# Attention fold turned over to feature rows and brought back by stacked identities, with new PSUM banks and a new instruction order

## Chip, cores and metric

The kernel runs on one core of one Trainium2 chip. The metric is the device time of one launch in microseconds; lower is better. Everything is float32. TensorE (PE) multiplies, VectorE (DVE) and ScalarE (ACT) bring results out of PSUM, GpSimd (POOL) does the inverse square roots by a power, SyncE (SP) issues the DMAs.

## Reference

```python
h = tok(x)                      # 64 clips x 45 tokens: patches of 16 frames, stride 8, x W^T + b, layernorm, gamma, beta
n = layernorm(h)
# linear attention, 8 heads, causal mask, no softmax
qs    = einsum('bti,hij->bhtj', n, Q)
Omega = einsum('bhtj,buj->bhtu', qs, n) * tril
es    = einsum('hij,buj->bhui', E, n)
h = h + einsum('bhtu,bhui->bti', Omega, es)
n = layernorm(h)
# 6 experts of three layers (64, 64, 64), router picks 2 of 6, weights by a softmax of the two
h = h + ffn(n)
```

## Kernel before

The 64 clips go in G = 8 groups of 8 clips (`GC`), taken as GP = 4 pairs of two `side`s. A tile by rows holds one side on partitions 0 to 44 and the other on 64 to 108 (`ROWS` = 109), with D = 64 features along the free axis; a tile by feature holds features on the partitions and the T = 45 tokens of several clips along the free axis.

Nothing is scheduled by a compiler. Each engine has its own list of calls, written by hand, and runs it strictly in that order; semaphores join the lists. A turn of the loop `for g in range(2, G - 1)` (five turns, g = 2 to 6) mixes four groups: tokens of group g + 3 (`x_transposes`, `x_copy`), projection of g + 2 (`y_products`, `y_add`, `y_square`, `y_variance`), attention of g, and router and experts of k = g - 1 together with the output of k - 1. Groups 0, 1 and 7 run in a prologue and an epilogue written out by hand.

Attention of a group, in order: `s_transposes`, `s_feat_copy` (ACT), `qs_products` (u = 0, 1), `qs_copy` (half on ACT, half on DVE), `omega_products` (u = 0, 1), `mask` 0 to 3 (DVE), `z_products` (u = 0, 1), `z_copy` 0 to 3 (ACT, into z_t by feature of two heads), `r_products` (u = 0, 1), `a_add` (DVE).

`r_products` is the fold over heads with E. Its stationary operand is a slice of z_t (128 x 64 or 128 x 45), the moving one is e_t with 65 columns, 64 features and their sum. It gives rows at once, 16 products for each u, accumulated over i in one bank (yb). `a_add` adds it to hbuf. Then `centre_a`, `a_square` (ACT), `a_variance`, rstd (POOL), `normalise_a`, `h_transposes` of the next turn, and the router (`router_hidden`, `rh_relu`, `router_logits`, `add_logits`) and the three expert pairs (`h1_products`, `h1_relu`, `h2_products`, `h2_relu`). The gate of a group is made a turn later on DVE (`make_probs`, `compare`, `pick`, `make_gate`), turned by `gate_transposes`, copied by `gate_t_copy`, spread by `gate_spread`, and meets h2 in `weigh` 0 to 2. `last_biases` and `last_layer` 0 to 2 make the output and `o_add` adds it.

PSUM has 8 banks: ring (0, 1), om (2, 3), zb (4, 5), ob (6, 7; tb and yb). All are used several times a turn, so many waits are there only for a bank to be free. Tokens of group 4 and later are transposed into ob, router results of groups 1 to 5 lie in ring.

PE's list in one turn, before: qs(g, 1), last_layer(g-3, 2), h_transposes(k), omega(g, 0), omega(g, 1), h1(k, 0), h1(k, 1), z(g, 0), z(g, 1), h2(k, 0), h2(k, 1), h1(k, 2), r(g, 0), y(g+2), router_hidden(k), r(g, 1), router_logits(k), h2(k, 2), gate_transposes(k-1), x_transposes(g+3), s_transposes(g+1), gate_spread(k-1, 0 to 2), last_biases(k-1), qs(g+1, 0), last_layer(k-1, 0), last_layer(k-1, 1).

## Time and profile before

| | |
|---|---|
| time, median of 3 runs | 144.93 us (144.9 to 145.53) |
| the profiled execution | 144.59 us, its span 142.8 us |
| granted TensorE clock | 1.00 over the span |
| instructions | 7110, of them 3014 matmuls and 3014 weight loads |

The span is what the hardware profiler saw between the first and the last instruction of the engines; 1.8 us of the profiled execution's time lie around it. Records of matmuls are pipelined and their ends are modelled, so the pace of a run of matmuls is read from its start to the start of what follows, not from the sum of durations. A float32 product is two matmul records and two loads. "issue" is time in which an engine waited for nothing that the profile shows.

### The profile page before, as it was taken

How to read it: one execution, taken by the hardware profiler on the slowest of the kernel's cores; microseconds unless marked ns; L12 is line 12 of the kernel's file. 1: busy time of each engine (PE TensorE's matmuls, PEld its weight loads, DVE VectorE, ACT ScalarE, POOL GpSimd, SP SyncE). 2: the span in 40 equal slices, each digit the busy share in tenths (PEclk: the TensorE clock that was granted, in tenths of full speed). 3: DMA queues.
4: the chain of work that ended last, by engine and by line, in shares of the span. 5: the costliest groups of instructions: out<-in, count | busy, mean ns of one | idle time of the engine just before them, and what ended most of it. 6: DMA issues, size and time to landing. Idle time of an engine off the chain costs nothing.

```text
span 142.8 us, 7110 instructions
## 1 busy us (share of the span) xinstructions
PE 128.9 (90%) x3014; PEld 106.4 (74%) x3014; DVE 94.4 (66%) x296; ACT 72.9 (51%) x209; POOL 48.4 (34%) x74
## 2 busy tenths in 40 slices
PE   5979889979969999999999999998998897999991
PEld 4768778757747778878876887697877785887890
DVE  0668366196438588768867775958695788776831
ACT  1322425435683964396429562775367536823720
POOL 7552805707172426242622354045504200020000
PEclk9999999999999999999999999999999999999999
DMA  4634122310000000120003000100010001000111
GB/s 79 135 78 81 10 53 63 76 34 7 0 7 0 5 0 5 33 57 0 5 18 68 5 5 5 27 5 5 5 26 5 5 2 30 5 0 5 30 30 28
DMA packets 12229, 3.69 MB, mean 26 GB/s; under 512 B 9190, under 2 KB 12198, under 8 KB 12198
## 3 DMA queue, kind: packets, MB, share of 16 engines
q1 hardware_dynamic: 12042, 3.15, 11.1%
q8 instruction: 24, 0.39, 1.2%
q10 hardware_dynamic: 156, 0.10, 0.3%
q14 instruction: 7, 0.06, 0.1%
HBM read 2.50 MB, written 0.74 MB: 23 GB/s over the span
## 4 chain that ended last, share of the span: by engine, by line
PE 67%; DVE 12%; issue 10%; ACT 6%; POOL 3%; DVEq 0%; ACTq 0%; POOLq 0%
PE banks L1132 10%; PE banks L1062 8%; PE banks L1289 8%; PE banks L1087 6%; PE banks L1219 5%; PE banks L1030 5%; DVE omega L719 5%; PE banks L1259 5%; PE banks L1115 4%; PE banks L984 4%; PE banks L1204 3%; POOL st L368 2%; ACT h L528 2%; PE banks L1279 2%; PE banks L1043 2%
## 5 line engine op out<-in xcount | busy, mean ns | idle before, releaser
L368 POOL TENSOR_TENSOR st<-st,minus_half 109x4 f32<-109x4 f32 x24 | 24.1, 1010 | 67.2 <-DVE st L656 67.2
L528 ACT ACTIVATE h<-banks,b_sb 128x180 f32<-128x180 f32 x48 | 16.8, 433 | 3.3 <-PE banks L1219 3.2
L1132 PE MATMUL banks<-e_t,z_t 128*64 128x65 f32 (+1 forms) x512 | 18.4, 222 | 0.0
L512 ACT ACTIVATE h<-banks,b_sb 128x360 f32<-128x360 f32 x24 | 12.5, 555 | 10.9 <-PE banks L1204 10.9
L1132 PEld LDWEIGHTS banks<-e_t,z_t 128*45 128x45 f32 (+1 forms) x512 | 16.4, 129 | 2.2 <-issue 2.0
L719 DVE TENSOR_TENSOR omega<-banks,causal 109x360 f32<-109x360 f32 x32 | 15.6, 526 | 3.6 <-PE banks L1087 3.6
L709 DVE COPY qs<-banks 128x360 f32<-128x360 f32 x16 | 8.5, 529 | 11.4 <-PE banks L1062 11.1
L1289 PE MATMUL banks<-w_w,h2w 64*64 64x64 f32 (+1 forms) x768 | 15.1, 218 | 0.1
L474 ACT COPY qs<-banks 128x360 f32<-128x360 f32 x16 | 7.4, 464 | 15.0 <-PE banks L1062 14.6
L1289 PEld LDWEIGHTS banks<-w_w,h2w 64*64 64x64 f32 (+1 forms) x768 | 14.1, 126 | 0.9 <-issue 0.3
L1115 PE MATMUL banks<-omega,s 45*64 45x180 f32 x256 | 13.6, 323 | 1.3 <-DVE omega L719 0.3
L483 ACT COPY z_t<-banks 128x360 f32<-128x360 f32 x32 | 12.6, 476 | 4.1 <-PE banks L1115 4.1
L1062 PE MATMUL banks<-s_feat,q_w 64*64 64x180 f32 x256 | 13.7, 322 | 0.9 <-issue 0.6
L1087 PE MATMUL banks<-qs,s_feat 64*64 64x180 f32 (+1 forms) x256 | 11.9, 319 | 1.8 <-DVE qs L709 1.1
L817 DVE TENSOR_TENSOR h2w<-banks,h 128x360 f32<-128x360 f32 x24 | 11.9, 526 | 1.8 <-PE banks L1259 1.8
L1219 PE MATMUL banks<-h,w_w 64*64 64x180 f32 x192 | 11.1, 322 | 2.1 <-ACT h L512 1.9
L1115 PEld LDWEIGHTS banks<-omega,s 45*64 45x64 f32 x256 | 8.3, 132 | 4.9 <-DVE omega L719 2.9
L1030 PE MATMUL banks<-tokw_t,x_t 128*64 128x64 f32 (+1 forms) x256 | 10.6, 244 | 0.9 <-ACT x_t L445 0.9
L1087 PEld LDWEIGHTS banks<-qs,s_feat 64*64 64x64 f32 (+1 forms) x256 | 8.5, 125 | 3.6 <-DVE omega L719 1.1
L1030 PEld LDWEIGHTS banks<-tokw_t,x_t 128*64 128x64 f32 (+1 forms) x256 | 9.7, 149 | 1.7 <-ACT x_t L445 1.0
L984 PE MATMUL banks<-ident 128*128 128x128 f32 x46 | 9.4, 356 | 1.7 <-POOL ident L352 1.7
L1062 PEld LDWEIGHTS banks<-s_feat,q_w 64*64 64x64 f32 x256 | 8.8, 132 | 2.5 <-issue 1.9
(113 smaller groups left out, 214.4 us busy)
## 6 DMA issues: line engine op xcount, KB each, us to landing
xin<-in_x_dram SPq DMA_DIRECT2D x16, 64.0 KB
out_dram<-hbuf SPq DMA_DIRECT2D x16, 45.0 KB, 1.7
w_w<-in_L_ffn_expert_w_dram SPq DMA_DIRECT2D x5, 96.0 KB, 2.5
xin<-in_x_dram SPq DMA_DIRECT2D x15, 28.0 KB
q_w<-in_L_attn_Q_dram SPq DMA_DIRECT2D x2, 128.0 KB, 2.9
e_raw<-in_L_attn_E_dram SPq DMA_DIRECT2D x1, 128.0 KB, 2.7
b_raw<-in_L_ffn_expert_b_dram SPq DMA_DIRECT2D x8, 1.5 KB
tokw_raw<-in_L_tok_W_dram ACTq DMA_DIRECT2D x1, 64.0 KB, 2.2
```

The source lines that it names most:

```text
L368: eng.tensor_tensor(st[0:ROWS, 1, :], st[0:ROWS, 0, :], minus_half[0:ROWS, :], ALU.pow).then_inc(done, 1)
L483: eng.copy(z_t[:].rearrange("p h (u k c) t -> p u c k h t", u=2, c=2)[:, u, side], z_bank(k, u, side)[:, 0:N].rearrange("p (k h t) -> p k ...
L528: done = eng.activation(h2[k % 2][:, 2 * e + side, :], h2_bank(k, e, side), ACT.Relu, bias=b2_sb[:, 2 * e + side:2 * e + side + 1])
L719: eng.tensor_tensor(omega[0:ROWS, u, :, j].rearrange("p c h t -> p c (h t)"), banks[0:ROWS, om_first(k, u):om_first(k, u) + 2, NH * j:NH * ...
L984: mm(bank[:, 0:128], ident[:], ident[:], start=True, stop=True)
L1030: done = mm(tb[clip_rows(side), D * p:D * (p + 1)], x_t[:, p, first:first + WIDTH[side]], tokw_t[:, chunk, :], start=chunk == 0, stop=chun ...
L1062: done = mm(QS_BANKS[u][half][top(par), NH * i:NH * (i + 1)], q_w[top(half), 2 * u + i, 64 * par:64 * par + 64], s_feat[top(half), clips, ...
L1087: done = mm(banks[clip_rows(side), om_first(k, u) + par, NH * j:NH * (j + 1)], s_feat[top(par), slot, 0:WIDTH[side]], qs[top(par), 2 * p + ...
L1115: done = mm(z_bank(k, u, side)[top(par), NH * j:NH * (j + 1)], s[k % 2][rows, 2 * u + j, :], omega[rows, u, par, j].rearrange("p h t -> p ...
L1132: done = mm(yb[clip_rows(side), (D + 1) * p:(D + 1) * (p + 1)], z_t[:, i, :, :].rearrange("p c t -> p (c t)")[:, first:first + WIDTH[side] ...
L1219: done = mm(h2_bank(k, e, side)[top(half)], w2_w[top(side), e, :], h1[top(side), e, half, :], start=True, stop=True)
L1289: done = mm(ob[half][clip_rows(side), D * j:D * (j + 1)], h2w[top(half), expert, 2 * j + side, 0:WIDTH[side]], w3_w[top(half), expert, :], ...
```

## The change

For groups 2 to 6 `r_products` gives way to `fold_products`, `fold_copy` and `fold_back`. The fold's stationary operand is now a slice of e_t (128 x 64), the moving one z_t with 90 columns (two clips); 8 products for each u, in the columns of zb[u] beside those that h1 and h2 of pair 2 use. The result lies by feature, two clips on partitions 0 to 63 and two on 64 to 127. DVE copies it to a new tile `fold` (128 x 90 for each u). `fold_back` multiplies slices of it (stationary, 64 x 64 or 64 x 45) with `eye` (two stacked identities and a column of ones, 65 moving columns), 8 products a group, into both banks of ring; `a_add` reads it there. POOL makes `eye` in the prologue.

Besides: router results of groups 0 to 5 go to om[0] and yb instead of zb[1] and ring; tokens of groups 5 and later are transposed into ring instead of ob; h2 of group 0, pairs 0 and 1, goes to ob. The waits follow the banks: `qs_products(g + 1, 0)` now waits for `x_copy(g + 3)`, `last_biases` no longer does but waits for the logits; `h1_relu(k, 2)` waits for the second fold_copy. And the lists are put in another order on PE, ACT and DVE, in the loop and in the prologue; on DVE mask 3 comes ahead of `centre_h`, `y_variance` behind `centre_logits`, and `weigh` 2 ahead of `normalise_a`.

```diff
+            def fold_copy(k, u):
+                dve.wait_ge(fold_in_psum[u], k - 1)
+                if k > 2:
+                    dve.wait_ge(r_in_psum, k)
+                eng.tensor_copy(fold[:, u, :], fold_bank(u)).then_inc(fold_copied[u], 1)
...
+            def fold_products(k, u):
+
+                pe.wait_ge(z_copied[2 * u], k + 1)
+                pe.wait_ge(z_copied[2 * u + 1], k + 1)
+                for i in range(HP):
+                    for q in range(2):
+                        first = 2 * (2 * u + q)
+                        done = mm(fold_bank(u)[top(q)], e_t[:, i, 0:D],
+                                  z_t[:, i, first:first + 2, :].rearrange("p c t -> p (c t)"),
+                                  start=i == 0, stop=i == HP - 1)
+                done.then_inc(fold_in_psum[u], 1)
+
+            def fold_back(k):
+                pe.wait_ge(h2_made[1], k)
+                if k == 2:
+                    pe.wait_ge(eye_made, 3)
+                for u in range(2):
+                    pe.wait_ge(fold_copied[u], k - 1)
+                    for q in range(2):
+                        for side in range(2):
+                            done = mm(ring[q][clip_rows(side), (D + 1) * u:(D + 1) * (u + 1)], fold[top(q), u, T * side:T * side + WIDTH[side]],
+                                      eye[top(q), :], start=True, stop=True)
+                done.then_inc(r_in_psum, 1)
...
             def router_hidden(k):
...
                 elif k < G - 2:
-                    pe.wait_ge(h2_made[1], k + 1)
+                    pe.wait_ge(z_copied[2], k + 2)
+                    pe.wait_ge(z_copied[3], k + 2)
...
             # qs_products(k, 0)
-                        pe.wait_ge(h2_made[1], k - 1)
-                        pe.wait_ge(l_added, k - 1)
+                        if k >= 3:
+                            pe.wait_ge(x_copied, min(k + 3, G))
+                        pe.wait_ge(l_added if k == 2 else a_ready, 1 if k == 2 else k)
+                        pe.wait_ge(h1_made[1] if k == 2 else h2_made[1], k - 1)
...
             # last_biases
-                pe.wait_ge(x_copied, min(k + 6, G))
+                if k < G - 3:
+                    pe.wait_ge(l_added, k + 2)
...
             # TensorE, prologue
             r_products(0, 0)
             s_transposes(1)
-            r_products(0, 1)
             x_transposes(3)
             qs_products(1, 0)
             qs_products(1, 1)
+            r_products(0, 1)
             omega_products(1, 0)
...
             h1_products(0, 1)
+            h1_products(0, 2)
             router_hidden(0)
             x_transposes(4)
             s_transposes(2)
             router_logits(0)
+            h2_products(0, 2)
+            qs_products(2, 0)
             h2_products(0, 0)
             h2_products(0, 1)
-            h1_products(0, 2)
-            h2_products(0, 2)
-            qs_products(2, 0)
...
             # TensorE, loop
                 h1_products(k, 2)
-                r_products(g, 0)
+                fold_products(g, 0)
+                fold_products(g, 1)
                 y_products(g + 2)
                 router_hidden(k)
-                r_products(g, 1)
+                fold_back(g)
+                h2_products(k, 2)
                 router_logits(k)
-                h2_products(k, 2)
                 gate_transposes(k - 1)
+                s_transposes(g + 1)
                 x_transposes(g + 3)
-                s_transposes(g + 1)
...
             # ScalarE, loop
-                qs_copy(g, 0)
                 qs_copy(g, 1)
                 h_feat_copy(k)
                 h1_relu(k, 0)
                 h1_relu(k, 1)
-                h_square(g + 1)
                 z_copy(g, 0)
                 z_copy(g, 1)
+                h_square(g + 1)
                 z_copy(g, 2)
                 z_copy(g, 3)
                 h2_relu(k, 0)
                 h2_relu(k, 1)
                 probs_exp(k - 1)
+                h1_relu(k, 2)
                 rh_relu(k)
                 s_wrap(g + 1)
-                h1_relu(k, 2)
-                y_square(g + 2)
                 h2_relu(k, 2)
                 gate_t_copy(k - 1)
+                y_square(g + 2)
                 a_square(g)
+                s_feat_copy(g + 1)
                 x_copy(g + 3)
-                s_feat_copy(g + 1)
                 l_exp(k)
+                qs_copy(g + 1, 0)
...
             # VectorE, loop
                 mask(g, 2)
+                mask(g, 3)
                 centre_h(g + 1)
-                mask(g, 3)
                 make_probs(k - 1)
                 compare(k - 1)
                 h_variance(g + 1)
                 pick(k - 1)
+                fold_copy(g, 0)
+                fold_copy(g, 1)
+                pick_two(k - 1)
                 invert_picked(k - 1)
                 make_gate(k - 1)
                 y_add(g + 2)
                 a_add(g)
                 centre_a(g)
-                y_variance(g + 2)
                 add_logits(k)
                 centre_logits(k)
+                y_variance(g + 2)
                 a_variance(g)
                 weigh(k - 1, 0)
                 weigh(k - 1, 1)
+                weigh(k - 1, 2)
                 normalise_a(g)
-                weigh(k - 1, 2)
                 qs_copy(g + 1, 0)
```

`pick_two` is the second half of the old `pick`, from `picked` on.

## Rows read from the trace of the kernel before

**Rows 1.** The page, part 1: busy us (share) and instructions
```profile
PE 128.9 (90%) x3014; PEld 106.4 (74%) x3014; DVE 94.4 (66%) x296; ACT 72.9 (51%) x209; POOL 48.4 (34%) x74
```

**Rows 2.** Stretches of the five loop turns, omega start to omega start
```profile
core 0: us, PE busy (x) PEld busy (x) DVE busy (x) ACT busy (x) POOL busy (x), PEclk, DMA share, GB/s
43.73:58.26 14.53, 14.24 (x371) 12.01 (x371) 10.88 (x36) 8.43 (x26) 5.68 (x7) 1.00 0.02 4
58.26:73.07 14.81, 14.29 (x371) 11.80 (x370) 10.84 (x35) 8.71 (x26) 5.68 (x7) 1.00 0.10 22
73.07:88.18 15.11, 14.48 (x372) 11.93 (x371) 10.88 (x35) 8.70 (x26) 5.67 (x7) 1.00 0.09 21
88.18:102.63 14.45, 13.71 (x363) 11.60 (x362) 10.93 (x35) 8.35 (x25) 5.67 (x7) 1.00 0.05 10
```

**Rows 3.** Timeline, TensorE: first omega product of group 7
```profile
116.26 0.83 PE L1087 MATMUL banks<-qs,s_feat 64*64 64x180 f32 x16
```

**Rows 4.** Chain that ended last, inside turn g = 3
```profile
60.06 0.52 DVE omega L719
60.58 0.33 DVE h_c L659
60.91 0.45 DVE omega L719
61.41 0.54 PE banks L1115 x8
...
63.09 1.08 PE banks L1132 x31
...
65.25 0.94 PE banks L1132 x31
```

**Rows 5.** Timeline of turn g = 3, TensorE
```profile
64.88 0.24 PE L1165 MATMUL banks<-h_feat,rw_diag 128*64 128x90 f32 x1
...
65.03 1.16 PE L1132 MATMUL banks<-e_t,z_t 128*45 128x65 f32 x32
...
69.24 0.84 PE L1062 MATMUL banks<-s_feat,q_w 64*64 64x180 f32 x16
69.91 1.09 PE L1289 MATMUL banks<-w_w,h2w 64*64 64x64 f32 x64
70.81 0.65 PE L1062 MATMUL banks<-s_feat,q_w 64*64 64x180 f32 x9
```

**Rows 6.** Timeline of turn g = 3, VectorE
```profile
64.56 0.18 DVE L784 SCALAR_TENSOR_TENSOR picked<-rank,ex 109x24 f32<-109x24 f32 x1 [1.47 <-ACT ex L521]
...
66.25 0.43 DVE L726 TENSOR_TENSOR hbuf<-banks,hbuf 109x260 f32<-109x260 f32 x1
...
69.83 0.43 DVE L740 TENSOR_TENSOR a_n<-a_c,st 109x256 f32<-109x256 f32 x1 [0.22 <-POOL st L368]
...
70.17 0.53 DVE L817 TENSOR_TENSOR h2w<-banks,h 128x360 f32<-128x360 f32 x1
```

**Rows 7.** Timeline of turn g = 3, ScalarE
```profile
61.59 1.54 ACT L483 COPY z_t<-banks 128x360 f32<-128x360 f32 x4
...
64.17 0.29 ACT L521 ACTIVATE ex<-probs 109x24 f32<-109x24 f32 x1
```

**Rows 8.** Timeline of weight loads (PEld), late in turns 3 and 4
```profile
71.82 0.15 PEld L1062 LDWEIGHTS banks<-s_feat,q_w 64*64 64x64 f32 x4 [0.69 <-issue]
...
86.94 0.14 PEld L1062 LDWEIGHTS banks<-s_feat,q_w 64*64 64x64 f32 x3 [0.55 <-issue]
```

**Rows 9.** Groups of instructions, VectorE: busy, mean ns
```profile
L662 DVE COPY tokw_whole<-banks 128x128 f32<-128x128 f32 x1 | 0.3, 292 | 3.8 <-PE banks L1299 3.8
...
L752 DVE TENSOR_TENSOR logits<-banks,rb_sb 109x24 f32<-109x24 f32 x8 | 1.4, 176 | 2.7 <-PE banks L1172 2.5
```

**Rows 10.** Timeline, prologue: the fold of group 0 and what follows
```profile
25.42 1.01 PEld L1132 LDWEIGHTS banks<-e_t,z_t 128*64 128x64 f32 x32
...
27.79 1.15 DVE L709 COPY qs<-banks 128x360 f32<-128x360 f32 x2 [3.88 <-PE banks L1062]
...
29.04 1.44 PE L1087 MATMUL banks<-qs,s_feat 64*64 64x180 f32 x32 [0.70 <-DVE qs L709]
...
41.59 1.46 PE L1062 MATMUL banks<-s_feat,q_w 64*64 64x180 f32 x32
```

More of the change, by code:

```diff
@@ L112, in audio_tower @@
         z_t = sb("z_t", [128, HP, GC, T])
+        fold = sb("fold", [128, 2, 2 * T])
+        eye = sb("eye", [128, D + 1])
         a_c = sb("a_c", [128, GP, D])
@@ L215, in audio_tower @@
         z_copied = [sem(f"z_copied{i}") for i in range(4)]
+        fold_in_psum = [sem(f"fold_in_psum{u}") for u in range(2)]
+        fold_copied = [sem(f"fold_copied{u}") for u in range(2)]
+        eye_made = sem("eye_made")
         r_in_psum, a_ready, a_centred, a_squared, a_var, a_rstd, a_normed, a_in_psum, h_feat_made = (
@@ L250, in h2_bank @@
         def h2_bank(k, e, side):
-            return (TURN_H2_BANKS if k < G - 2 else H2_BANKS if k < G - 1 else LAST_H2_BANKS)[e][side][:, layer_cols(k, e)]
+            return (FIRST_H2_BANKS if k == 0 else TURN_H2_BANKS if k < G - 2 else H2_BANKS if k < G - 1 else LAST_H2_BANKS)[e][side][:, layer_cols(k, e)]
         REST_LOADED = 16 * 16
@@ L411, in _ @@
                 done.then_inc(pool_step if part == 0 else spread_made, 1)
+            eng.memset(eye[:, D:D + 1], 1.0).then_inc(eye_made, 1)
+            for half in range(2):
+                pool.wait_ge(eye_made, 1 + half)
+                rows = slice(64 * half, 64 * half + 64)
+                eng.tensor_copy(eye[rows, 0:D], ident[rows, rows]).then_inc(eye_made, 1)
+            pool.wait_ge(eye_made, 3)
             rstd(st1, y_var, y_rstd, 1)
@@ L511, in h1_relu @@
                     act.wait_ge(h2_in_psum[e], k)
+                if e == 2 and 1 <= k < G - 2:
+                    act.wait_ge(fold_copied[1], k)
                 eng.activation(h1[:, e, :, :], banks[:, h1_bank(k, e):h1_bank(k, e) + 2, layer_cols(k, e)], ACT.Relu,
@@ L562, in _ @@
             qs_copy(1, 1)
-            a_square(0)
             z_copy(1, 0)
             z_copy(1, 1)
+            a_square(0)
             h_square(2)
@@ L573, in _ @@
             h1_relu(0, 1)
+            a_square(1)
             rh_relu(0)
-            a_square(1)
+            h1_relu(0, 2)
             x_copy(4)
             s_feat_copy(2)
+            h2_relu(0, 2)
+            qs_copy(2, 0)
+            l_exp(0)
             h2_relu(0, 0)
-            h1_relu(0, 2)
-            h2_relu(0, 1)
-            l_exp(0)
-            h2_relu(0, 2)
             for g in range(2, G - 1):
                 k = g - 1
-                qs_copy(g, 0)
                 qs_copy(g, 1)
+                if g == 2:
+                    h2_relu(0, 1)
                 h_feat_copy(k)
@@ L606, in _ @@
                     gate_t_copy(k - 1)
+                if has_project(g):
+                    y_square(g + 2)
                 a_square(g)
+                s_feat_copy(g + 1)
                 if has_tokens(g):
                     x_copy(g + 3)
-                s_feat_copy(g + 1)
                 l_exp(k)
-            qs_copy(G - 1, 0)
+                qs_copy(g + 1, 0)
             qs_copy(G - 1, 1)
@@ L722, in mask @@
                                   ).then_inc(om_masked[i], 1)
+            def fold_copy(k, u):
[3 more added lines that the diff above has]
+                eng.tensor_copy(fold[:, u, :], fold_bank(u)).then_inc(fold_copied[u], 1)
             def a_add(k):
                 dve.wait_ge(r_in_psum, k + 1)
-                eng.tensor_tensor(h_of(k), r_ps[0:ROWS], h_of(k), ALU.add).then_inc(a_ready, 1)
+                if 2 <= k < G - 1:
+                    eng.tensor_tensor(h_of(k).rearrange("p (u q) d -> p u q d", q=2),
+                                      banks[0:ROWS, RING:RING + 2, 0:2 * (D + 1)].rearrange(
+                                          "p q (u d) -> p u q d", u=2),
+                                      h_of(k).rearrange("p (u q) d -> p u q d", q=2), ALU.add).then_inc(a_ready, 1)
+                else:
+                    eng.tensor_tensor(h_of(k), r_ps[0:ROWS], h_of(k), ALU.add).then_inc(a_ready, 1)
             def centre_a(k):
@@ L875, in _ @@
             a_add(0)
-            centre_a(0)
             mask(1, 0)
             mask(1, 1)
+            mask(1, 2)
+            mask(1, 3)
+            centre_a(0)
             h_sums(2)
-            mask(1, 2)
             centre_h(2)
-            mask(1, 3)
             a_variance(0)
@@ L895, in _ @@
             a_variance(1)
+            qs_copy(2, 0)
             normalise_a(1)
-            qs_copy(2, 0)
             for g in range(2, G - 1):
@@ L997, in x_transposes @@
                 pe.wait_ge(x_loaded[k % 3], 64 * (k // 3 + 1))
-                if k >= 4:
+                if k >= 5:
+                    pe.wait_ge(a_ready, k - 2)
+                elif k >= 4:
                     pe.wait_ge(y_added, k)
@@ L1209, in h2_products @@
                 pe.wait_ge(h1_made[e], k + 1)
-                if k < G - 2 and e == 0:
+                if k == 0 and e == 0:
+                    pe.wait_ge(a_ready, 2)
+                    pe.wait_ge(y_added, 4)
+                    pe.wait_ge(x_copied, 5)
+                elif k < G - 2 and e == 0:
                     pe.wait_ge(h1_made[1], k + 1)
```

23 lines of the change are left out of this document (16 added, 7 removed).

## Prediction

> **What bounds it now.** I read the page first: TensorE is busy 90% of the span, DVE 66%, ACT 51% [rows 1]. Cut at the start of omega_products, the loop turns take 14.53, 14.81, 15.11 and 14.45 us (g = 2 to 5), with PE busy 13.7 to 14.5 us in each and DVE about 10.9 [rows 2]. The fifth turn goes from 102.63 to the first omega product of group 7 at 116.26, 13.6 us [rows 2, 3]. The clock is full, so nothing hangs on it. So PE is the bound, but an in-order one: I therefore read the chain for where another engine interrupts it. In turn g = 3 it leaves PE once early: mask 2, centre_h, mask 3 on DVE, and only then the last quarter of z_products at 61.41 [rows 4]. From there to the end of the turn it is PE alone, r_products with 1.08 and 0.94 us among it [rows 4].
>
> I count time in turn g = 3 from its omega start, 58.26, and lay the new lists over its rows. Marks: a_add starts at 7.99 (66.25), the second half of the queries, qs(g+1, 1), at 12.5 (70.8), the next omega at 14.81 [rows 2, 5, 6].
>
> **The fold on TensorE.** Removed: 32 products in 1.08 + 0.94 = 2.02 us [rows 4]. Added: 16 products of 90 moving columns with a 128 x 64 stationary. That very shape is in the trace, router_hidden: two products (4 records) from 64.88 to the next line's start at 65.03, 0.15 us, two side by side in the columns of the array, so 0.075 us a product [rows 5]. 16 x 0.075 = 1.2 us. fold_back is 8 products with 64-row operands and 65 columns; last_layer's 32 products of 64 columns (64 records) run from 69.91 to 70.81, 0.028 us each, so 0.23 us [rows 5]. New sum 1.43, saved about 0.6 us a turn on PE. Bounds: saving 0.6 at most; if loads were not hidden, none (rival C).
>
> One rule of the Trainium skill speaks against this. TensorE: Matmul & The Clock Gate, Part 3 (the mechanism of packing, what overlaps) says that a weight load overlaps matmuls in flight only where its row group differs, and here all stationaries fill all 128 rows. The trace disagrees: router_hidden's loads cost its matmuls nothing visible [rows 5]. By the page the fold would be no shorter than before, which is rival C.
>
> **The new hop through DVE.** fold_copy 0 and 1 move 128 x 90 from PSUM. No such row exists; a 109 x 24 read costs 0.18 and a 128 x 128 copy 0.29 us [rows 9], so 0.25 each, 0.5 us a turn. They lie behind pick's rank and ahead of `picked`, where DVE stands idle 1.47 us for probs_exp on ACT [rows 6]: cost nothing. If that cover went, 0.5 us a turn. They must also be in time. z_copy 3 ends at 63.13, 4.9 in my count, bound by ACT's own list [rows 7]; fold_products(1) then ends at 5.6, fold_copy 1 at 5.95, and PE, after y_products and router_hidden, asks for it at about 6.7. h1_relu(k, 2) on ACT waits for the same copy, but stands behind probs_exp, which ends at 6.2 [rows 7]; behind it stand rh_relu, s_wrap, h2_relu(2) and gate_t_copy. So no wait, by 0.25 us on ACT, which is the thinnest margin of all.
>
> **Masks.** Putting mask 3 before centre_h lets z_products end 0.33 us earlier [rows 4]. z_copy 2 and 3 gain little, since ACT is continuously busy there; h1(k, 2) and the fold's first half do gain.
>
> **Where PE's gain stops.** Fold and masks give PE 0.9 us by the time of fold_back, which ends at 7.0 where r_products ended at 7.8. But a_add does not move: it is at the end of a DVE string (picked at 6.3 after ACT's probs_exp, four small operations, gate parts, y_add) and stays at 7.99 [rows 6]. x_transposes needs a_ready (8.42) as before, and ends at 8.9; gate_spread (0.84) and last_biases (0.32) end at 10.05. qs(g+1, 0) now waits for x_copy: a_add, centre_a, a_square, s_feat_copy, x_copy give 10.15. It starts at 10.2 where it was at 10.98 (69.24) [rows 5]. What ends last after it is weigh 2, whose bank qs(g+1, 1) reuses. On DVE weigh 2 was behind normalise_a (0.35 us start to start, 0.22 wait for POOL) [rows 6]; ahead of it, it ends at 11.65 where it ended at 12.44. PE with qs(0) and two last_layers is at 11.9. So qs(g+1, 1) starts at 11.9, not 12.5, and the next omega follows 1.6 us later (0.75 + 0.5 + 0.35), at 13.5.
>
> **Sum over the turns**, done likewise for each: g = 2, DVE has b3's two operations too, 14.53 to 13.8, 0.75 saved. g = 3, 14.81 to 13.5, 1.3. g = 4, 15.11 to 13.5, 1.6. g = 5, without x, 14.45 to 13.25, 1.2. g = 6, without y, 0.65. Together 5.5 us. But 0.69 and 0.55 of it, in g = 3 and 4, are pauses in the middle of qs(g+1, 1) that stand under "issue" [rows 8]; nothing in the edit touches them, so I leave them in: 5.5 - 1.24 = 4.3 us.
>
> **Prologue.** r_products(0, 1), 1.0 us of loads [rows 10], moves into a place where PE waits 0.70 us for DVE's qs copy [rows 10]; queries of group 1 then start about 0.8 earlier, omega(1, 0) 0.4 earlier. Masks of group 1 in one string end 1.0 us earlier, but h_transposes(0) has POOL's rstd ahead of it, so only 0.25 is left there. Then h1(0, 2), the relus in PE's order and h2(0, 0), (0, 1) behind the queries of group 2 bring qs(2, 0) from 41.59 [rows 10] to about 40; two h2 stages now lie behind it, and omega(2, 0) starts 1.0 us earlier. Bounds 0 (a_n of group 1 late) and 1.3. The epilogue's lists are the same but for qs_copy(7, 0) on ACT, and shift whole. eye costs POOL three small operations, in time that it spends waiting.
>
> **Forecast.** 4.3 + 1.0 = 5.3 us. 144.59 - 5.3 = 139.3 for an execution like the profiled one; the median of the runs lies 0.34 above it, so 139.6 us.
>
> **Rivals.**
> A, the forecast: about 139.6, own range 138.2 to 141.3. With the pauses gone, 138.4. Chance 0.55.
> B, only PE's saving counts and the end of the turn is held by something I set as free (x_copy ahead of the queries, weigh waiting for the gate): 0.5 us a turn, 2.5 in all, no prologue gain: 142.4. For it: qs(g+1, 0) gets a wait on the last of a five-step string; against it: that string ends 0.8 us before the old start. Chance 0.22.
> C, weight loads not hidden. Loads pace at 1.01/32 = 0.032 us [rows 10], 0.064 for the two records of a pair of products side by side, so per product 0.032 x 2 = 0.064 and with its 0.075 of matmul 0.14: 16 make 2.2 us, fold and back 2.45 against 2.02. h2(2), its relu and gate_t_copy come 1.0 later than forecast, the queries 0.5: 5.3 - 2.5 = 2.8 saved, 142.1. Chance 0.05.
> D, all is eaten up: the copy hop holds PE by its whole saving. 144.5 to 145.4. Chance 0.07.
> E, slower: ACT held at h1_relu(k, 2). fold_copy 1 is behind masks, centre_h, compare, h_variance and pick on DVE, and ACT's list stands while it waits; rh_relu, h2_relu(2) and gate_t_copy are behind. My margin is 0.25 us; beyond it, each us late is late for gate_spread, once 0.5 us more slack is used, and the turn's saving of 0.86 (4.3/5) is gone at some 1.6 us. With 2.1 us late, five turns cost 0.5 each and it is 144.93 + 2.5 - 1.0 = 146.4. Against it: DVE has 1.47 us of idle time exactly there [rows 6]. Chance 0.11.
>
> Measurement can tell about 0.5% (0.7 us) from no change. Faster by more: A, B, C and the edge of D, 0.83; within: 0.07; slower: 0.10. The range takes in A and B and C: 138.0 to 143.4.
>
> **What would show it.** After: loop turns of 13.3 to 14.1 us; the fold's 16 matmul records of each u in 0.6 us; fold_copy 0.25 us, in the idle time ahead of `picked`; fold_back without a wait on DVE; a_add still 8.0 after the omega start; qs(g+1, 0) released by ACT's x_t; weigh 2 followed at once by qs(g+1, 1); DVE busier by 0.5 us a turn, PE down by some 3 us in all. If PE shows a wait for `fold` or ACT one at h1_relu of pair 2, the hop was mis-sized; if the turns are 14 us and end on other waits than x_t and h2w, B was right.

## The result and the profile after

The changed kernel takes 139.06 us in the median of 6 runs (138.78 to 140.88), the kernel before 145.11 in 6 runs (144.58 to 145.53). The ratio is 0.9566 with a 95% interval of 0.9536 to 0.9597: faster by some 4.3%. All ratios here leave out executions that took over 1.5% more than the fastest of their kernel. The profiled execution took 138.96 us with a span of 137.2, where before it was 144.59 and 142.8, so 5.6 us of span are to be accounted for. The forecast was 139.6 with 5.3 us of span.

The first row is part 1 of the page after, to be held against [rows 1].

```profile
PE 125.3 (91%) x2934; PEld 103.8 (76%) x2934; DVE 96.8 (71%) x306; ACT 73.6 (54%) x209; POOL 49.0 (36%) x77
```

TensorE (PE) has 3.6 us less to do, VectorE (DVE) 2.4 us more, of which 2.5 are the ten fold copies. Next the loop turns, cut at the start of omega_products as in [rows 2].

```profile
42.14:56.03 13.89, 13.69 (x354) 11.25 (x354) 11.47 (x38) 9.28 (x28) 6.02 (x9) 1.00 0.02 4
56.03:70.68 14.65, 13.44 (x355) 11.41 (x354) 11.43 (x37) 8.95 (x26) 6.32 (x8) 1.00 0.10 21
70.68:84.15 13.47, 13.21 (x356) 11.31 (x355) 11.31 (x37) 8.95 (x26) 5.32 (x7) 1.00 0.12 25
84.15:97.73 13.58, 13.43 (x348) 11.20 (x347) 11.38 (x37) 8.59 (x25) 5.43 (x8) 1.00 0.05 11
97.73:110.74 13.01, 12.50 (x315) 10.50 (x315) 10.38 (x35) 8.10 (x24) 3.27 (x4) 1.00 0.05 12
```

The five turns last 68.60 us together. Before it was 116.26 - 43.73 = 72.53, so the loop gives 3.93 us. The loop begins at 42.14 and no longer at 43.73: the prologue gives 1.59. From the last mark to the end it is 26.46 and was 26.54. The sum is 5.60, the whole difference. One turn hardly gains: g = 3, 14.65 after 14.81. The TensorE timeline of that turn shows why, and shows the new order.

```profile
56.03 1.44 PE L1134 MATMUL banks<-qs,s_feat 64*64 64x180 f32 x32
...
60.50 1.46 PE L1192 MATMUL banks<-z_t,e_t 128*64 128x90 f32 x32
61.79 1.09 PE L1073 MATMUL banks<-tokw_t,x_t 128*64 128x64 f32 x32
62.69 0.35 PE L1237 MATMUL banks<-h_feat,rw_diag 128*64 128x90 f32 x4
62.97 0.46 PE L1205 MATMUL banks<-eye,fold 64*64 64x65 f32 x16
63.24 0.49 PE L1296 MATMUL banks<-h,w_w 64*64 64x180 f32 x8
...
66.32 0.84 PE L1107 MATMUL banks<-s_feat,q_w 64*64 64x180 f32 x16 [0.26 <-issue]
66.96 1.13 PE L1367 MATMUL banks<-w_w,h2w 64*64 64x64 f32 x64
67.89 0.81 PE L1107 MATMUL banks<-s_feat,q_w 64*64 64x180 f32 x16
68.51 0.54 PE L1367 MATMUL banks<-w_w,h2w 64*64 64x64 f32 x21
69.99 0.42 PE L1367 MATMUL banks<-w_w,h2w 64*45 64x64 f32 x11 [0.94 <-issue]
```

L1192 is fold_products, L1205 fold_back. Start to start, the 16 products take 61.79 - 60.50 = 1.29 us and fold_back 63.24 - 62.97 = 0.27. Neither waits. The second half of the queries starts at 67.89, 11.86 after the omega start; the last row has a pause of 0.94 us in the middle of the third last_layer, under "issue", with no engine named. Without it the turn would be 13.7 us.

Now VectorE in the same turn, for [rows 6]: mask 3 is in one string with the others, the fold copies lie where DVE was idle, `picked` has no wait for ACT left, and a_add starts at 63.89, 7.86 after the omega start. centre_a (L680) takes 0.72 us, which is told of below.

```profile
57.04 1.84 DVE L740 TENSOR_TENSOR omega<-banks,causal 109x360 f32<-109x360 f32 x4
...
61.39 0.25 DVE L749 COPY fold<-banks 128x90 f32<-128x90 f32 x1 [0.18 <-PE banks L1192]
62.01 0.25 DVE L749 COPY fold<-banks 128x90 f32<-128x90 f32 x1 [0.37 <-PE banks L1192]
62.34 0.18 DVE L819 SCALAR_TENSOR_TENSOR picked<-rank,ex 109x24 f32<-109x24 f32 x1
...
63.89 0.42 DVE L754 TENSOR_TENSOR hbuf<-banks,hbuf 109x260 f32<-109x260 f32 x1
64.34 0.72 DVE L680 SCALAR_TENSOR_TENSOR a_c<-hbuf 109x256 f32<-109x256 f32 x1
```

And ScalarE (ACT), first the h1_relu of pair 2 in turn g = 2, then the same operation in g = 3, and the x_copy of g = 3. The copy of the fold and ACT meet within a few tenths: in one turn ACT waits 0.36 us for it, in the other four not. x_copy ends at 66.23, just ahead of the queries at 66.32.

```profile
48.71 0.56 ACT L532 ACTIVATE h<-banks,b_sb 128x360 f32<-128x360 f32 x1 [0.36 <-DVE fold L749]
...
62.38 0.56 ACT L532 ACTIVATE h<-banks,b_sb 128x360 f32<-128x360 f32 x1
...
65.76 0.47 ACT L463 COPY x_t<-banks 128x368 f32<-128x368 f32 x1
```

### The profile page after: what moved, and what is told of

It reads as the page before. It is cut to its first block, busy times and chain, and to the rows that moved or that the text cites. A ratio compares the mean times of both kernels' runs of the same rounds, so it can differ in the third digit from the quotient of the medians.

```text
span 137.2 us, 6986 instructions
## 1 busy us (share of the span) xinstructions
PE 125.3 (91%) x2934; PEld 103.8 (76%) x2934; DVE 96.8 (71%) x306; ACT 73.6 (54%) x209; POOL 49.0 (36%) x77
## 4 chain that ended last, share of the span: by engine, by line
PE 74%; DVE 10%; issue 7%; ACT 4%; POOL 3%; DVEq 0%; POOLq 0%; ACTq 0%
PE banks L1367 9%; PE banks L1107 8%; PE banks L1134 8%; PE banks L1162 7%; PE banks L1296 6%; PE banks L1192 5%; PE banks L1277 5%; PE banks L1336 5%; PE banks L1073 4%; PE banks L1179 4%; PE banks L1025 4%; POOL st L380 2%; DVE omega L740 2%; PE banks L1357 2%; PE banks L1220 2%
## 5 line engine op out<-in xcount | busy, mean ns | idle before, releaser
L740 DVE TENSOR_TENSOR omega<-banks,causal 109x360 f32<-109x360 f32 x32 | 14.9, 525 | 2.3 <-PE banks L1134 2.3
L501 ACT COPY z_t<-banks 128x360 f32<-128x360 f32 x32 | 13.2, 473 | 5.3 <-PE banks L1162 5.3
L1367 PEld LDWEIGHTS banks<-w_w,h2w 64*45 64x45 f32 (+1 forms) x768 | 14.0, 126 | 2.4 <-issue 1.1
L1107 PE MATMUL banks<-s_feat,q_w 64*64 64x180 f32 x256 | 13.0, 318 | 1.0 <-issue 0.5
L1134 PE MATMUL banks<-qs,s_feat 64*64 64x180 f32 (+1 forms) x256 | 12.7, 320 | 1.1 <-DVE omega L740 0.8
L1162 PE MATMUL banks<-omega,s 45*64 45x180 f32 x256 | 13.1, 323 | 0.1
L852 DVE TENSOR_TENSOR h2w<-banks,h 128x360 f32<-128x360 f32 x24 | 11.4, 524 | 1.8 <-PE banks L1336 1.8
L1277 PE MATMUL banks<-h_feat,w_w 64*64 64x180 f32 x192 | 10.8, 318 | 0.0
L1025 PEld LDWEIGHTS banks<-ident 128*128 128x128 f32 x46 | 7.6, 246 | 2.7 <-POOL ident L364 1.7
```

Source lines behind the costliest of these rows:

```text
L501: eng.copy(z_t[:].rearrange("p h (u k c) t -> p u c k h t", u=2, c=2)[:, u, side], z_bank(k, u, side)[:, 0:N].rearrange("p (k h t) -> p k ...
L740: eng.tensor_tensor(omega[0:ROWS, u, :, j].rearrange("p c h t -> p c (h t)"), banks[0:ROWS, om_first(k, u):om_first(k, u) + 2, NH * j:NH * ...
L1025: mm(bank[:, 0:128], ident[:], ident[:], start=True, stop=True)
L1107: done = mm(QS_BANKS[u][half][top(par), NH * i:NH * (i + 1)], q_w[top(half), 2 * u + i, 64 * par:64 * par + 64], s_feat[top(half), clips, ...
L1134: done = mm(banks[clip_rows(side), om_first(k, u) + par, NH * j:NH * (j + 1)], s_feat[top(par), slot, 0:WIDTH[side]], qs[top(par), 2 * p + ...
L1162: done = mm(z_bank(k, u, side)[top(par), NH * j:NH * (j + 1)], s[k % 2][rows, 2 * u + j, :], omega[rows, u, par, j].rearrange("p h t -> p ...
```

## The experiments

Twelve kernels, in four questions. "Rel" is the time since the omega start of the turn. Of each kernel one execution was traced, so a row says what happened in that one.

### Is it the order alone? Masks, weigh, prologue on the kernel before

**Masks.** On the kernel before, mask 3 goes ahead of centre_h, and on ACT z_copy 0 and 1 ahead of h_square.

```diff
                 mask(g, 2)
-                centre_h(g + 1)
                 mask(g, 3)
+                centre_h(g + 1)
```

> The kernel before with one part of the change alone: mask 3 ahead of centre_h on DVE in the loop, and z_copy 0 and 1 ahead of h_square on ACT. Theory (TensorE is the bound and gains what a wait ahead of z_products gave): 0.33 us in each of five turns less what ACT's string of z_copy takes back, 1.0 to 1.6 us faster than before, 143.5 to 144.1. Rival (the mask order is worth nothing without the rest, since the copies of z by ACT end no earlier): within 0.4 us of before.

Measured 144.31 against 144.53, ratio 0.9961 [0.9931, 0.9991]: at most 0.6 us, short of the theory's 1.0. DVE no longer interrupts z_products, but the pauses under "issue" grew: 0.60 and 0.47 of TensorE's time, where the kernel before had 0.36 and 0.22. In g = 3 PE reached the second half of the queries at rel 12.26 instead of 12.55 and stopped in the same place, after the same record of qs(g+1, 1), until rel 13.52, where it had been 13.56 before.

```profile
71.49 0.38 PE L1062 MATMUL banks<-s_feat,q_w 64*64 64x180 f32 x4 [0.60 <-issue]
...
86.29 0.37 PE L1062 MATMUL banks<-s_feat,q_w 64*64 64x180 f32 x3 [0.47 <-issue]
```

**Weigh.** On the kernel before, weigh(k-1, 2) goes ahead of normalise_a.

```diff
-                normalise_a(g)
                 weigh(k - 1, 2)
+                normalise_a(g)
```

> The kernel before with weigh 2 ahead of normalise_a on DVE in the loop, nothing else. Theory (the second half of the queries waits for weigh 2 at the end of the turn): 0.3 to 0.5 us in each of five turns, 1.5 to 2.5 us faster, 142.6 to 143.6. Rival (TensorE alone sets the end of the turn, weigh 2 is in time): within 0.4 us of before.

Measured 144.86 against 144.53, 1.0005 [0.9974, 1.0036]: nothing. DVE did its part, TensorE did not follow. The three rows are DVE's string of weigh, and TensorE's second half of the queries and what comes behind it.

```profile
68.76 1.41 DVE L817 TENSOR_TENSOR h2w<-banks,h 128x360 f32<-128x360 f32 x3
```

```profile
70.93 0.65 PE L1062 MATMUL banks<-s_feat,q_w 64*64 64x180 f32 x9
72.48 0.38 PE L1062 MATMUL banks<-s_feat,q_w 64*64 64x180 f32 x4 [0.91 <-issue]
```

weigh 2 now ends at 70.17, but the queries still start at 70.93, rel 12.55, as before (70.81 in [rows 5]): qs(0) and two last_layers had kept PE till then. So weigh 2 was not what ended last before. The pause of 0.91 is longer than the 0.36 before although PE came no sooner; the traced execution was the slowest of the twelve (145.84).

**Prologue.** On the kernel before, r_products(0, 1) goes behind the queries of group 1, the four masks of group 1 make one string, and z_copy 0 and 1 go ahead of a_square.

```diff
-            r_products(0, 1)
             x_transposes(3)
...
             qs_products(1, 1)
+            r_products(0, 1)
             omega_products(1, 0)
```

> The kernel before with one part of the prologue's new order alone: the second half of the fold of group 0 behind the queries of group 1, and the four masks of group 1 in one string with ACT's copies of z ahead of the square. Banks, groups 1 and 2 and the loop as before. Theory (prologue's gain of 1.6 us comes half from here): 0.6 to 1.0 us faster than before. Rival (what is gained at the first h_transposes is lost behind it, because the rest of the gain needs the new banks of h2 and the router): within 0.3 us.

Measured 144.92 against 145.47, 0.9964 [0.9937, 0.999]. The loads of omega(2, 0) start at 42.97 instead of 43.70, 0.73 us earlier. Part of that was lost again to pauses of 0.91, 0.50 and 0.39 us later on, so the 0.5 us gained lies between the theory's 0.6 and the rival's 0.3. The rest of the 1.59 us comes from what this kernel leaves out, h1(0, 2), the relus and h2 in their new places.

### Is it the fold alone?

**Fold by rows in the new order.** The changed kernel, but with the old fold (32 products of 65 columns) in one piece at fold_back's place, and no copies on DVE.

```diff
-                fold_products(g, 0)
-                fold_products(g, 1)
...
                 router_hidden(k)
-                fold_back(g)
+                rows_in_ring(g)
```

> The changed kernel with its banks and lists, but the fold made by rows as before (32 products of 65 columns) in one bank of ring at the place of fold_back, with no copy and no return; h1_relu of pair 2 waits for no copy. Theory (the fold itself is worth 0.6 us of TensorE a turn, of which some is lost to slack): 0.4 to 0.8 us a turn slower than the changed kernel, 141 to 143. Rival (the gain is in the order and the banks): within 0.5 us of the changed kernel, 139 to 139.6.

Measured 143.19, 0.989 [0.9843, 0.9938]. So the new order and banks without the new fold are worth 1.1%, and nearly all of that is the prologue: the loop starts at 42.44, 1.29 us earlier than before, while the five turns take 72.35 us and took 72.53.

```profile
62.96 2.05 PE L1187 MATMUL banks<-e_t,z_t 128*64 128x65 f32 x64 [0.47 <-ACT h L546]
```

The row says where the rest went: 2.05 us for the products instead of 1.29 + 0.27, and a wait of 0.47 for the bank, which the short fold_back does not have since it comes when that relu is done. That is up to 0.96 us a turn; the turns are 0.75 us longer in the mean (72.35 us for five, against 68.60), as the theory had it, though the time lies 0.19 us above its range.

**Fold alone.** The kernel before, with the new fold: the products of both halves in the place of the first r_products, both copies behind pick, fold_back in the place of the second r_products. All lists are otherwise the old ones. fold_back writes to banks that gate_transposes and s_transposes use too, so these two got a wait for a_add.

```diff
-                r_products(g, 0)
+                fold_products(g, 0)
+                fold_products(g, 1)
                 if has_project(g):
                     y_products(g + 2)
                 router_hidden(k)
-                r_products(g, 1)
+                fold_back(g)
```

> The kernel before with the fold alone: fold_products at the place of the first r_products of groups 2 to 6, fold_copy behind pick's rank, fold_back at the place of the second, into the two banks of om instead of ring, so that gate_transposes and s_transposes wait for a_add. All lists, other banks and the prologue as before. Theory (TensorE was the bound of the old turn, so its 0.6 us a turn come through by themselves): 2.0 to 3.0 us faster than before. Rival (DVE's string up to a_add holds the rest of the turn as soon as TensorE is earlier, so the order is needed to gain from the fold): under 1.2 us faster.

Measured 146.74 against 144.83, 1.01 [1.0068, 1.0132]: neither the 2 to 3 us of the theory nor any of the rival's gain came. But the 1.0% is not the cost of the edit at full clock. Of twelve executions one had a granted clock of 1.00, and it was the fastest: 145.22, 0.39 above the median of the kernel before. The other eleven had 0.94 to 0.99 and took 145.69 to 147.88. The traced one is the one at full clock, and its five turns take 72.75 us, after 72.53: the part that takes work from TensorE gains nothing in the loop if it comes alone, and most of what it loses besides goes with the lower clock. Why the clock is lower, no trace shows. The rows of turn g = 3 (omega start 59.34) are ScalarE's list and the TensorE product that waits for it.

```profile
65.25 0.29 ACT L538 ACTIVATE ex<-probs 109x24 f32<-109x24 f32 x1
66.70 0.34 ACT L520 ACTIVATE rh<-banks,rb_sb 128x90 f32<-128x90 f32 x1 [1.15 <-PE banks L1228]
66.94 0.34 ACT L476 ACTIVATE s<-h_c,st 109x64 f32<-109x64 f32 x1
67.18 0.55 ACT L529 ACTIVATE h<-banks,b_sb 128x360 f32<-128x360 f32 x1
```

```profile
67.78 0.54 PE L1282 MATMUL banks<-h,w_w 64*64 64x180 f32 x8 [0.39 <-ACT h L529]
```

Both halves of the fold (1.29 us) now stand ahead of y, where one stood (0.97 from its start to that of y). router_hidden starts at rel 6.96 instead of 6.62, rh_relu is later by that, and h1_relu(2) stands behind it in ACT's list. So h2(2) starts at rel 8.44, where it was at 8.15 before. The added waits for a_add do not show on TensorE in this run's turns: it waits 0.39 us for h1_relu(2) each time, and for no operation of DVE. The turns differ: g = 2 takes 15.33 us instead of 14.53, with a pause of 0.57 us under "issue" that the kernel before does not have there, and the four others take 57.42 together instead of 58.00.

**Fold and ACT's order.** The same kernel, and h1_relu(2) ahead of rh_relu and s_wrap, h2(2) ahead of router_logits, as in the changed kernel.

```diff
                 probs_exp(k - 1)
+                h1_relu(k, 2)
                 rh_relu(k)
                 s_wrap(g + 1)
-                h1_relu(k, 2)
...
                 fold_back(g)
-                router_logits(k)
                 h2_products(k, 2)
+                router_logits(k)
```

> This kernel is the kernel before with the fold alone (the kernel of the run before this comparison, which took 1.01 times the time of before), and two pieces more: ScalarE's list has h1_relu(2) ahead of rh_relu and s_wrap, and TensorE's list has h2(2) ahead of router_logits. Theory: the fold saves TensorE about 1 us a turn, and what kept it from the time was ScalarE's order, in which h1_relu(2) came at rel 8.0 behind two operations that wait longer now. With it ahead, h2(2) starts at about rel 7.6 instead of 8.37, and of a turn of 14.9 some 0.6 to 0.8 us go, in 4 turns 2.4 to 3.2: 142.0 to 143.5 against 144.9 for before, a ratio of 0.98 to 0.99. Rival: other pieces of the changed kernel are needed too (the places of y, of the router's banks, of the x banks, the masks' order, the late scale and square of y); then something else ends at the old time, and this one lies within 0.7 us of the kernel before, or above it still, with h1_relu(2) early and h2(2) or gate_transposes late all the same.

Measured 143.76 against 145.36, 0.9875 [0.9834, 0.9916]. Two moves, one on ACT and one on TensorE, turn 1.0% slower into 1.25% faster; which of the two carries it was not tried.

```profile
66.72 0.49 PE L1282 MATMUL banks<-h,w_w 64*64 64x180 f32 x8
67.14 0.29 PE L1235 MATMUL banks<-rw_diag,rh 128*64 128x24 f32 x4
67.75 0.35 PE L1298 MATMUL banks<-ident,gate_parts 110*64 110x110 f32 x2 [0.32 <-DVE hbuf L750]
```

Here the turn's omega start is 59.21. h2(2) starts at rel 7.51, and what PE waits for next is a_add (hbuf), by the wait which these two kernels add. The changed kernel has fold_back in the ring banks, its gate_transposes needs no a_add, and it starts at rel 7.86 instead of 8.54. The move of router and x to other banks makes room for that; what each of the other moves brings, no run shows. The turns take 71.49 us together in this kernel, after 72.75 with the fold alone and 72.53 before, and that is with a lower clock at the end of g = 2:

```profile
PEclk9999999999999997799999999999999999999999
```

From 54.49 to 59.21, from the queries to the next omega, TensorE needs 4.72 us, where before it needed 3.51 (54.75 to 58.26), and the turn takes 15.60 us instead of 14.53. The four turns at full clock take 55.89 us instead of 58.00, with the fold alone 57.42, in the changed kernel 54.71. Five of the six executions had a clock of 0.986 to 0.988; the only one at 1.00 was the fastest, 143.18. It is the theory's case, though the time lies 0.26 us above its range.

### What does a late hop cost?

**Late copies.** The changed kernel, with the two fold copies behind make_gate on DVE.

```diff
                 pick(k - 1)
-                fold_copy(g, 0)
-                fold_copy(g, 1)
                 pick_two(k - 1)
                 invert_picked(k - 1)
                 make_gate(k - 1)
+                fold_copy(g, 0)
+                fold_copy(g, 1)
```

> The changed kernel with both fold copies behind make_gate instead of behind pick's rank on DVE. Theory (the hop costs nothing only because it lies in DVE's idle time): copies come 1.3 us later, ACT stands at the relu of pair 2 and TensorE at fold_back, a_add 0.5 us later; 0.7 to 1.3 us a turn slower than the changed kernel, 142.5 to 145.5, so most of the gain gone. Rival (there is slack in the turn besides): under 0.3 us a turn, below 140.6.

Measured in four executions 148.03, 148.25, 152.16 and 152.43 us, the first two at a granted clock of 0.977, the others at 0.943. The ratio against the kernel before, 1.0233 [1.017, 1.0295], is that of the first two. The time is above the 145.5 that the theory allowed, though its 0.7 to 1.3 us a turn came in four turns of five. The copies start at 64.48, and this is h1_relu(2) in turn g = 3, whose omega start is 56.97:

```profile
65.00 0.56 ACT L532 ACTIVATE h<-banks,b_sb 128x360 f32<-128x360 f32 x1 [1.83 <-DVE fold L749]
```

h1_relu(2) is at rel 8.03 instead of 6.35. The profiled execution has a span of 146.5, 9.3 us over the changed kernel's. The first four turns, 42.12 to 102.22, take 60.10 instead of 55.59: 1.1 us each. The fifth takes 17.78 instead of 13.01. Half of the loss is there, and the clock row of the page, the granted clock in 40 slices, shows what is different in it:

```profile
PEclk9999999999999999999999999999998579999999
```

The stretches around the fall (columns as in [rows 2]):

```profile
108.00:112.00 4.00, 2.04 (x45) 1.41 (x42) 2.41 (x11) 1.98 (x8) 0.76 (x2) 1.00 0.01 2
112.00:116.00 4.00, 3.86 (x32) 3.42 (x34) 2.60 (x8) 1.39 (x6) 1.01 (x1) 0.55 0.01 4
116.00:120.00 4.00, 4.00 (x118) 3.51 (x110) 1.24 (x4) 0.93 (x2) 0.00 (x0) 0.59 0.01 4
```

The granted clock stood at 1.00 up to 112 us and at 0.55 and 0.59 in the 8 us behind, near the lower of its two levels (1.2 of 2.4 GHz). Two things come together in that turn. TensorE waits 1.82 us at fold_back, where it waited 0.90 in the turn before:

```profile
95.62 0.46 PE L1205 MATMUL banks<-eye,fold 64*64 64x65 f32 x16 [0.90 <-DVE fold L749]
...
110.33 0.60 PE L1205 MATMUL banks<-eye,fold 64*64 64x65 f32 x16 [1.82 <-DVE fold L749]
...
112.66 1.58 PE L1336 MATMUL banks<-gate_t,spread 64*128 64x184 f32 x6
...
117.76 0.52 PE L1107 MATMUL banks<-s_feat,q_w 64*64 64x180 f32 x4
```

And the work itself is slower: from gate_spread to the second half of the queries it is 117.76 - 112.66 = 5.10 us, in the changed kernel 109.20 - 106.47 = 2.73, with no wait in either. These 2.4 us and what the same clock costs around them are over half of the 4.8. Ahead of the fall TensorE had stood idle for the fold in turn after turn (0.8 to 0.9 us, then 1.82, with 2.04 us busy of the 4.00 up to 112); that this brought the clock down is likely, and no run tried it by itself.

### centre_a and the pauses

**POOL waits.** The changed kernel, and GpSimd waits for centre_a before it scales y, so that the two don't lie side by side.

```diff
                 if has_project(g):
+                    if g >= 2:
+                        pool.wait_ge(a_centred, g + 1)
                     scale_y(g + 2)
```

> The changed kernel with one wait more on GpSimd: the gamma product of group g + 2 waits until centre_a of group g is done. centre_a takes 0.72 us beside that product and 0.42 alone. Theory (the two engines hold each other up, and centre_a stands on the string that ends at x_copy, which releases the queries): centre_a falls to 0.42 to 0.46 us, the queries start 0.2 to 0.3 us earlier, 0.5 to 1.2 us faster than the changed kernel. Rival (TensorE is full, the earlier copy finds it busy, or gpsimd's own string now ends too late): within 0.3 us of it.

Measured 139.40, 0.9587 [0.9549, 0.9624]; the changed kernel has 0.9566. centre_a fell from 0.72 to 0.42 us and the first half of the queries came at rel 10.12 instead of 10.29. The time is the rival's case, within 0.3 us. But centre_logits, which POOL's operation now lies beside, took 0.52 us instead of 0.18, and the pause behind the queries grew from 0.94 to 1.22. In g = 2, POOL's operation lies beside the splitting of b3, which takes 0.79 us instead of 0.28, and TensorE waits 0.23 us for the logits behind it. The pause in g = 3:

```profile
70.71 0.42 PE L1369 MATMUL banks<-w_w,h2w 64*45 64x64 f32 x11 [1.22 <-issue]
```

**The stream shifted.** Three kernels change nothing in the loop and move TensorE's list by a few instructions. In two of them, one or two of the six keep_clock products of the prologue give way to 12 or 24 narrow ones; in the third, 24 waits that are already satisfied stand ahead of the first s_transposes.

```diff
-            keep_clock(6, om[0])
+            keep_clock(5, om[0])
+            for _ in range(12):
+                mm(om[0][0:32, 0:1], ident[:, 0:32], ident[:, 0:1], start=True, stop=True)
```

```diff
             keep_clock(6, om[0])
+            for _ in range(24):
+                pe.wait_ge(consts, 1)
```

> The changed kernel with one of six clock-keeping products of the prologue replaced by 12 narrow ones (32 x 1), so that every later instruction of TensorE lies some 44 places further on in its stream. No work of the loop is touched. Theory (the pause under issue of 0.94 us late in turn 3 comes from the fetch of TensorE's instructions and hangs on where in the stream the dense stages fall): the pause moves, shrinks or vanishes, 0.2 to 0.9 us of change. Rival (it hangs on what waits or transfers are there at that time): the pause stays where it is within 0.1 us.

> The same with two of the six replaced by 24 narrow products, some 88 places further on in the stream. Theory (fetch): the pauses are others again than in the run with 12. Rival: same place and size as in the changed kernel.

> The changed kernel with 24 waits on a semaphore long reached in TensorE's list of the prologue, ahead of the first s_transposes, where the array is idle for 0.6 us: no product is touched, only the later ones lie further on in the stream. Theory (the pause of turn 3 belongs to a place in the stream): it moves or changes by more than 0.3 us, and the whole with it. Rival (it belongs to the data or the transfers of that time): the pause stays at 0.8 to 1.1 us before the third last_layer of turn 3.

With 12 products: 139.93, 0.9645 [0.9599, 0.9691]. With 24: 143.11, 0.983 [0.9776, 0.9884]. With 24 waits: 139.76, 0.9638 [0.9586, 0.969]. None beats the changed kernel. With 12 products the traced execution took 143.72 us, where the other five took 139.75 to 141.21.

In the first the long pause left turn g = 3 and stood in g = 4:

```profile
72.32 0.31 PE L1107 MATMUL banks<-s_feat,q_w 64*64 64x180 f32 x1 [0.15 <-issue]
...
87.54 0.45 PE L1367 MATMUL banks<-w_w,h2w 64*64 64x64 f32 x16 [1.31 <-issue]
```

In the second no pause of 0.5 us is left in the loop and turn g = 3 takes 57.92 to 71.32, 13.40 us, but the granted clock is down at 14 to 21 us, where the products were exchanged, and again near 108 us:

```profile
PEclk9999869999999999999999999999999599999999
```

That fall does not explain its time: the traced execution, at a mean clock of 0.975, is the fastest of the six with 141.55 us, and three others at 0.996 to 1.000 took 143.01 to 143.37. What makes this kernel slow at full clock stays open.

In the third, the pauses are in other places than in the changed kernel, in two turns:

```profile
70.23 0.45 PE L1367 MATMUL banks<-w_w,h2w 64*45 64x64 f32 x17 [1.03 <-issue]
...
84.83 0.38 PE L1220 MATMUL banks<-ident,a_n 109*128 109x109 f32 x2 [0.74 <-issue]
```

In the changed kernel 11 matmul records of that last_layer lie behind the pause, here 17, and a second pause is at the h_transposes that ends the next turn. By its size alone, 1.03 us, the first of them falls in the rival's band of 0.8 to 1.1; the place decides. The trace counts 6998 instructions here, 6986 in the changed kernel: 12 more, and the pause lies 6 matmuls and 6 loads, 12 instructions, earlier in the work. With 12 products it counts 7030, 44 more. There the pause of g = 3 has 33 records behind it (one of the queries and the 32 of last_layer), 22 matmuls and 22 loads, 44 instructions, earlier. It keeps its place in the list to the instruction, and only its length changed, to 0.15.

**Both edits** (POOL waits, and 24 waits on TensorE):

> The changed kernel with both the wait of GpSimd for centre_a and the 24 waits of TensorE. Theory (the 0.24 us that the shorter centre_a gives each turn with tokens was eaten by a longer pause): if the pause is smaller here, 0.5 to 1.2 us faster than the changed kernel, 137.8 to 138.6. Rival (TensorE is full either way): within 0.3 us of the run with the 24 waits alone.

Measured 139.67, 0.9618 [0.9565, 0.9672]: again the changed kernel's time, within the intervals, and the rival's case. The traced execution took 142.35, the others 139.16 to 140.89. It has pauses of 0.52, 0.76 and 1.28 us in g = 2 to 4 and a fall of the clock near 16 us, where the queries take 2.54 us instead of 1.46, with all six wide products of the prologue in place.

That a pause goes with a place in TensorE's list is shown: moving the list moves it by as many instructions. Its length is not: it grew where PE came sooner (masks, POOL waits), but also where PE did not (weigh). What it is, is inferred. The queue that the profile calls "instruction" moves a packet of some 16 KB shortly ahead of each. This is its row for 67.2 to 67.5 us of the changed kernel (packets, MB, share):

```profile
q8 instruction: 1, 0.02, 22.6%
```

Packets at 69.6 and 84.6 (before), 67.3 (after), 69.9 (weigh), 69.0 and 83.8 (masks), 67.7 (POOL waits), 67.6 and 82.3 (24 waits) each come 2.2 to 3.0 us ahead of the end of a pause. The trace of before has 24 such packets, and most have no pause behind them. TensorE seems to wait for its own instructions where there is one. No run removed the fetch, so this stays an inference.

## Why the prediction was right, and where it was not

**Fold.** Foreseen 1.2 + 0.23 us, measured 1.29 + 0.27: a product takes 0.081 us and not 0.075. Rival C, loads not hidden, is out. Under the 1.29 us lie the weight loads of the same 32 records, for 1.28:

```profile
60.50 1.28 PEld L1192 LDWEIGHTS banks<-z_t,e_t 128*64 128x64 f32 x32 [0.26 <-issue]
```

The Trainium skill has, in TensorE: Matmul & The Clock Gate, Part 3, that a load overlaps matmuls in flight only if its row group differs; all of these fill 128 rows, and the measurement decides against that rule here. The same Part, under The mechanism, also lets a load go ahead into the background weight buffer; that would fit, as would the change of columns from one product to the next, and the trace does not tell them apart.

**The hop.** The copy was sized right (0.25 foreseen, 0.252 mean of 10). fold_copy 1 ended at rel 6.23, not 5.95, since fold_products(1) was ready later; so the margin of 0.25 us was none, and in turn g = 2 ACT waited 0.36: by the prediction's own sign the hop was mis-sized there. TensorE shows no wait behind it in that turn, since ACT has slack.

**The end of the turn.** a_add at 7.86 (7.99), qs(g+1, 0) at 10.29 behind x_copy (10.2) and qs(g+1, 1) at 11.86 (11.9) came as forecast. The step that "what ends last after it is weigh 2" was wrong of the kernel before: moving weigh alone gave nothing. PE itself arrived at rel 12.5. Nor is it right of the changed kernel: there weigh 2 ends at 67.56, and the queries start at 67.89 without a wait, so PE itself is the last again, 0.6 us earlier than before. How much of that a late weigh 2 would take, no run tried.

**Pauses.** I left 1.24 us of "issue" in, as if they were fixed. They are not: by the loads, as I counted, it was 1.24 before and 1.08 after, one pause in place of two (by the matmuls 0.58 and 0.94), and it changes with every edit. That the sum came out (3.93 for 4.3) is in part luck: with the pauses taken off, I had 0.6 us for g = 3 and 1.05 for g = 4, and they gained 0.16 and 1.64. The others gained 0.64, 0.87 and 0.62 for 0.75, 1.2 and 0.65.

**Prologue.** 1.59 us and not 1.0. Queries of group 2 start at 39.37, not at about 40, and h_transposes(0) 0.77 us earlier, not 0.25: its a_n comes with only 0.32 us of wait. The prologue kernel shows 0.73 of the 1.59 as the three moves alone.

**The terms are not a sum.** This is the flaw in the working. In the traced loops order without fold gains 0.18 us, fold without order loses 0.22, both gain 3.93. I had worked in the new order throughout, so the total held; but read as an independent term, "fold 0.6 a turn" would have been wrong. A piece that carries much of it is h1_relu(2) ahead of rh_relu on ACT, together with h2(2) ahead of router_logits: in g = 3 to 6 they bring 1.53 us to the fold, of the 2.71 that all moves together bring. The prediction names them only as places in a list and gives no price.

**Rival E** did not come, but its price holds. It made a hop 1.6 us late the point at which the saving is gone. The late copies made ACT wait 1.83 us and cost 1.1 a turn, over the 0.79 which a turn saves (3.93/5). The fall of the clock was in no rival. Rival B foresaw a time of 142.4; its mechanism, the end of the turn held by x_copy, is seen at 66.32 only as 0.26 us of wait, which the row puts under "issue" though x_copy ends just ahead of it.

## What to carry to other kernels

When work leaves the bounding engine, follow the operation that stood behind it through the lists of the other engines: the saving arrives only when the next producer in line is not behind something that now comes later. Test parts one at a time and with their partner, for two edits that are worth next to nothing in a loop (0.18 us gained, 0.22 lost) can gain 3.93 together. Look where a ratio comes from, too: the 1.1% of the order was the prologue's, and most of the 1.0% of the fold alone went with a lower clock. A new hop between engines needs its place in the lists more than it needs to be short.

## What the runs showed of the hardware that was not expected

- TensorE stops for 0.2 to 1.3 us under "issue" at places that go with the position in its own list, to the instruction (12 and 44 further on, 12 and 44 earlier in the work). Where a faster stretch lies ahead of such a place, the stop was longer (0.36 to 0.60 with the masks, 0.94 to 1.22 with POOL waiting), so small gains vanish there; but in the weigh kernel it was 0.91 with nothing faster ahead.
- A VectorE operation with SBUF operands beside a GpSimd operation is stretched: centre_a 0.72 us beside POOL's scaling of y, 0.42 alone; centre_logits 0.52 for 0.18. The Trainium skill has in SBUF — State Buffer, Who interferes with whom, that a VectorE operation with two SBUF inputs contends with a GpSimd one that reads SBUF, and that the order of issue decides who blocks, the other waiting for the whole instruction. POOL's operation runs from 64.05 to 64.78 and centre_a ends at 65.06; by the page it would be 64.78 + 0.42 = 65.20, so the trace agrees within 0.14 us. It did not matter for the time.
- The granted clock fell to 0.55 to 0.59 over the 8 us behind a wait of 1.82 us in the kernel with late copies, and near 16 us in the kernel with 24 narrow products in place of two wide ones, where the queries took 2.27 us instead of 1.46. The narrow products alone are not the reason: the kernel with both edits kept the wide ones and fell there too.
- Eleven of twelve executions with the fold alone had a mean clock of 0.94 to 0.99, where the kernel before and the changed kernel have 1.00 in most.
